# Query tiles behind the keys' product, norms from PSUM, a sigmoid unit ahead of the expert loop, and later gate transposes

## The diff under test

TensorE's program for a unit puts all four query tiles behind "xk", one of them ahead of the keys' sum and three behind it. ScalarE's relu follows that order. The norms' first product reads the query tile from PSUM and applies relu itself, and the bank of a query tile is claimed by the norms' first product, not by ScalarE's relu. A sigmoid-weighted unit (Silu) on one column stands ahead of the expert loop. The transposes of the gate weights move from ahead of the first unit's keys to behind them, and ScalarE's copy of their result moves too.

```diff
 # routing, TensorE's slots
-            (0, "S"): [("rx", 0), ("rx", 1), ("rx", 2), ("rx", 3), ("gw", 0)],
+            (0, "S"): [("rx", 0), ("rx", 1), ("rx", 2), ("rx", 3)],
+            (0, "B"): [("gw", 0)],
...
 # routing, ScalarE
+        elif at == (0, "A"):
+            self.kernel.rsqrt(act, ...)
+        elif at == (0, "B"):
             act.wait_ge(self.gw_ps, 1)
             nc.scalar.activation(self.gw[:, :, :], self.tile("gw", 0)..., ACT.Copy).then_inc(self.gw_done, 1)
-            act.wait_ge(self.vec_in, 96)
             nc.scalar.activation(self.triR[:, :], self.tri, ACT.Copy).then_inc(self.rounded, 1)
-        elif at == (0, "A"):
-            self.kernel.rsqrt(act, ...)
...
 # linear attention, TensorE's order in a unit
-                    + [("qt", u - 1)] * late + side.pe("B", u) + [("q", u, 0), ("q", u, 1)] + [("m", u - 1)] * late + side.pe("C", u)
-                    + [("xk", u), ("q", u, 2), ("q", u, 3)] + side.pe("D", u) + [("ks", u)] + side.pe("E", u) + [("o", u - 1)] * late + side.pe("F", u))
+                    + [("qt", u - 1)] * late + side.pe("B", u) + [("m", u - 1)] * late + side.pe("C", u)
+                    + [("xk", u)] + side.pe("D", u) + [("q", u, 0), ("ks", u), ("q", u, 1), ("q", u, 2), ("q", u, 3)] + side.pe("E", u) + [("o", u - 1)] * late + side.pe("F", u))
...
+            if kind == "q":
+                return sig.norm_done, 4 * TB * u + 4 * i + 1
...
 # ScalarE
-                    relu_q(u, 0)
-                    relu_q(u, 1)
                     if u > first:
                         finish_m(u - 1)
                     side.act(act, u, "C")
                     ...                              # xk_hi
-                    relu_q(u, 2)
-                    relu_q(u, 3)
                     for n in weights_at(u, "D"):
                         weights(n)
                     side.act(act, u, "D")
+                    relu_q(u, 0)
                     wait(act, sig.ks_ps, 1, u, 1)
                     wait(act, sig.norm_done, 4 * TB, u, 0)
                     nc.scalar.activation(ksum[:, :], tile("ks", u), ACT.Copy).then_inc(sig.ksum_done, 1)
+                    for t in range(1, TB):
+                        relu_q(u, t)
...
 # VectorE, norms
-                    nc.vector.tensor_tensor(qk[:, :], q[:, t, :], ksum[:, :], ALU.mult).then_inc(sig.norm_done, 1)
+                    nc.vector.scalar_tensor_tensor(qk[:, :], tile("q", u, t), 0.0, ksum[:, :], ALU.max, ALU.mult).then_inc(sig.norm_done, 1)
...
 # the expert loop
+        first_silu = sb(mem, "ex_first_silu", [P, 1], F32)
...
                 act.wait_ge(cleared_last, 1)
+
+                nc.scalar.activation(first_silu[:, :], fetched[:, U - 1, 0:1], ACT.Silu)
                 with act.Fori(0, STEPS // U) as it:
```

More of the change, by code:

```diff
@@ L334, in act @@
             self.squares(act, 3)
+        elif at == (0, "A"):
+            self.kernel.rsqrt(act, None, self.ve[:, :], self.sd[:, :], None, None, self.act_done, self.dve_done, 1)
+        elif at == (0, "B"):
             act.wait_ge(self.gw_ps, 1)
             nc.scalar.activation(self.gw[:, :, :], self.tile("gw", 0)[:, 0:C * E].rearrange("p (c e) -> p c e", c=C), ACT.Copy).then_inc(self.gw_done, 1)
-            act.wait_ge(self.vec_in, 96)
             nc.scalar.activation(self.triR[:, :], self.tri, ACT.Copy).then_inc(self.rounded, 1)
-        elif at == (0, "A"):
-            self.kernel.rsqrt(act, None, self.ve[:, :], self.sd[:, :], None, None, self.act_done, self.dve_done, 1)
         elif at == (0, "D"):
@@ L895, in freed @@
             kind, u, i = key
-            per = {"k": (sig.k_lo, TB), "kv": (sig.kv_lo, 1), "qt": (sig.qs_lo, PAIRS), "q": (sig.q_done, TB), "m": (sig.m_lo, 2),
+            per = {"k": (sig.k_lo, TB), "kv": (sig.kv_lo, 1), "qt": (sig.qs_lo, PAIRS), "q": (sig.norm_done, 4 * TB), "m": (sig.m_lo, 2),
                    "xk": (sig.xk_lo, C), "ks": (sig.ksum_done, 1), "o": (sig.o_added, C)}
+            if kind == "q":
+                return sig.norm_done, 4 * TB * u + 4 * i + 1
             return (per[kind][0], per[kind][1] * u + i + 1) if kind in per else side.freed(key)
```

## The computation

```
xn = layernorm(x)
# linear attention, 32 heads of 64
q, k, v = relu(xn @ Wq), relu(xn @ Wk), xn @ Wv
kv      = k^T v                               # per head
norm    = clip(q . sum_s(k), 1e-6)            # per row and head
lin     = ((q @ kv) / norm) @ Wo + bo
# grouped attention, 16 query heads, 4 key heads, rotary, causal softmax
h   = xn + softmax(mask(q2 k2^T)) v2 @ wo
# routed experts: 32, top 4, and one shared
xf  = rmsnorm(h) * ln2
p   = softmax(xf @ gate^T); sel = top4(p + bias); cw = normalised p[sel]
moe = sum_e cw_e * (silu(xf @ weg_e) * (xf @ weu_e)) @ wed_e
shared = (silu(xf @ wsg) * (xf @ wsu)) @ wsd
out = x + lin + h + moe + shared
```

## Baseline

| | us |
|---|---|
| time, median of 3 runs (1495.24 to 1500.98) | 1499.97 |
| the profiled execution, its own time | 1504.94 |
| its span in the trace | 1502.9 |
| TensorE busy | 1312.3 (87%) |
| VectorE busy | 1115.6 (74%) |
| ScalarE busy | 848.8 (56%) |
| GpSimd busy | 666.3 (44%) |

### One profiled run, no edit

One profiled execution on the slowest core, in us unless ns is written; L12 is line 12 of the kernel. 1 busy time (PEld: TensorE's weight loads), 2 busy tenths in 40 slices (PEclk: granted clock), 3 DMA queues, 4 the chain that ended last, 5 costly groups with the idle time before them and its releaser, 6 DMA issues. The chain is left out here.

```text
span 1502.9 us, 25273 instructions
## 1 busy us (share of the span) xinstructions
PE 1312.3 (87%) x7593; PEld 1138.3 (76%) x7593; DVE 1115.6 (74%) x2302; ACT 848.8 (56%) x1900; POOL 666.3 (44%) x730
## 2 busy tenths in 40 slices
PE   3899989997999899959996899489999878988995
PEld 3788868886888688847785788388888867777884
DVE  7687878877888788836588875477777747877785
ACT  3677766776777677734442333188999933333331
POOL 2455555654555555521111366555555534433331
PEclk8899999999999999989998999789999988998997
DMA  5000000000696200031001132189999942231113
GB/s 173 19 15 1 1 26 15 1 2 19 263 339 192 72 1 1 1 123 57 28 1 42 35 111 97 60 289 312 310 311 311 310 155 89 67 95 50 50 53 122
DMA packets 102633, 158.54 MB, mean 105 GB/s; under 512 B 11232, under 2 KB 58752, under 8 KB 102528
## 3 DMA queue, kind: packets, MB, share of 16 engines
q1 hardware_dynamic: 94080, 138.37, 27.7%
q0 software_dynamic: 6144, 16.79, 3.5%
q10 hardware_dynamic: 2304, 2.10, 0.4%
HBM read 101.63 MB, written 68.55 MB: 113 GB/s over the span
## 5 line engine op out<-in xcount | busy, mean ns | idle before, releaser
L1402 POOL TENSOR_TENSOR gqa_prob<-gqa_prob,gqa_rinv 128x128 f32<-128x128 f32 (+3 forms) x260 | 213.6, 852 | 214.8 <-DVE gqa_rinv L1594 214.8
L959 POOL TENSOR_TENSOR lin_q<-lin_q,lin_rn 128x512 f32<-128x512 f32 x64 | 69.0, 1079 | 313.5 <-DVE lin_rn L1068 313.1
L1455 ACT ACTIVATE gqa_prob<-ps,gqa_nmax 128x128 f32<-128x128 f32 (+3 forms) x260 | 133.9, 528 | 67.6 <-DVE gqa_nmax L1566 67.6
L1395 POOL TENSOR_TENSOR gqa_t<-gqa_swap,sinr 128x512 f32<-128x512 f32 x80 | 103.9, 1300 | 74.2 <-ACT gqa_swap L1441 73.4
L1566 DVE CUSTOM_DVE_ANT_0 ps<-ps,mask 128x128 f32<-128x128 f32 (+3 forms) x260 | 119.4, 519 | 18.8 <-PE ps L114 18.5
L112 PE MATMUL ps<-lin_w_hi,xT_hi 128*128 128x512 f32 x256 | 109.2, 426 | 7.9 <-PEq L1798 5.5
L1847 POOL TENSOR_TENSOR ex_wd_lo<-ex_fetched,ex_wd_hi 128x256 fp32r<-128x256 f32 x76 | 67.9, 893 | 105.2 <-ACT ex_wd_hi L1867 105.2
L112 PE MATMUL ps<-gqa_k_hi,gqa_q_hi 128*128 128x128 f32 (+3 forms) x260 | 90.9, 350 | 24.0 <-DVE gqa_q_lo L1588 15.1
L112 PE MATMUL ps<-ex_x_hi,ex_wgu_hi 128*128 128x256 f32 x304 | 93.4, 307 | 17.2 <-DVE ex_x_lo L1887 17.2
L1604 DVE TENSOR_TENSOR gqa_pT_lo<-ps,gqa_pT_hi 128x512 fp32r<-128x512 f32 (+1 forms) x198 | 106.0, 586 | 0.3 <-ACT gqa_pT_hi L1465 0.3
L113 PE MATMUL ps<-lin_w_lo,xT_hi 128*128 128x512 f32 x256 | 105.8, 413 | 0.0
(11 more groups left out here) (287 smaller groups left out, 4412.0 us busy)
## 6 DMA issues: line engine op xcount, KB each, us to landing
ex_fetched<-expert_weights SPq DMA_DIRECT2D x79, 384.0 KB, 4.6
ex_rows<-expert_rows SPq DMA_DIRECT2D x80, 256.0 KB, 4.3
expert_out<-ex_y SPq DMA_DIRECT2D x76, 256.0 KB, 4.1
expert_rows<-cos_sin SPq DMA_DIRECT2D x36, 512.0 KB, 8.0
expert_weights<-in_weg SPq DMA_DIRECT2D x32, 128.0 KB, 2.8
expert_weights<-in_weu SPq DMA_DIRECT2D x32, 128.0 KB, 2.8
expert_weights<-in_wed SPq DMA_DIRECT2D x32, 128.0 KB, 2.9
x<-in_x SPq DMA_DIRECT2D x4, 512.0 KB, 5.5
```

Of the source, the lines that this page charges most:

```text
L959: nc.gpsimd.tensor_tensor(at, at, rn[:, t, :].unsqueeze(2).to_broadcast([P, GH, LIN_D]), ALU.mult).then_inc(sig.qn_done, 1)
L1395: nc.gpsimd.tensor_tensor(t2[:, r % 2, :], swap[:, r % 2, :], sinr[:, batch * S:(batch + 1) * S], ALU.mult).then_inc(t2_done.sem, 1)
L1402: last = nc.gpsimd.tensor_tensor(at, at, rinv[:, n % 2, i:i + 1].to_broadcast([P, (i + 1) * P]), ALU.mult)
L1455: nc.scalar.activation(prob[:, n % 2, off[i]:off[i + 1]], score(n, i), ACT.Exp, bias=nmax[:, n % 2, i:i + 1], scale=-1.0, accum_out=rsum[: ...
```

## Measured

Faster: a run takes 5.0% less time than it did.

The kernel after the change takes 1424.28 us (median of 4 runs, 1423.04 to 1426.90). The kernel before, run beside it, takes 1500.47 us. The ratio is 0.950, with a 95% interval from 0.9472 to 0.9527. The forecast was 1453 us, with a range from 1430 to 1482: the direction was right, and the gain of 76 us was 29 us larger than forecast.

The account below looks back on a forecast made before the run. The prediction took DMA engines to bound the expert loop, TensorE the linear parts, with VectorE's routing holding most of the first. Its sum was 1500 - 17 - 20 + 2 - 6 - 6 = 1453 us, 1430 to 1482 in 8 of 10.

Parts of the forecast that it names:

- -17 us for the loop: Expert loop: 19 iterations, 11.8 us each, were to take 0.9 us less apiece, -17 us.
- -18 for the second linear half: Second linear half: -20 us for the scaled-query wait, +2 us for one query tile fewer ahead of the key sums.
- -12 for the first: First linear half: -6 us from the wait for late small loads moving behind the first keys, -6 us from shorter norms.
- both table loads leave the loop, and only one stays ahead of it: Expert loop: the sigmoid unit in front removes two loads per iteration, 38 of 1.28 us in all; one stays ahead.
- the DMA engines' busy share of 0.94 holds an iteration near 11.1 us: Expert loop: DMA engines, 0.94 busy at 304 GB/s, let an iteration shrink from 11.8 to 11.1 us for certain.
- the wait for the scaled queries in the second half would all but go: Second linear half: some 4 us more TensorE work covers a 2.5 us wait a unit, 20.5 us in all.
- this is worth 20 us less 2: Second linear half: -20 us for the vanished scaled-query wait, +2 us for less work hiding the last split.
- the loss of one query tile ahead of the keys' sum costs 2 us: Linear parts: one query tile, not two, stands ahead of the key sums to hide the last split, +2 us.
- the first linear half is held by VectorE's routing and gains only 6 us besides the start: First linear half: VectorE's routing chain holds the rest of it; shorter norms give -6 us.
- TensorE waiting little in both halves: Both linear parts: TensorE sets the time and waits little; no size given for this claim.
- the later gate transposes give 6 us: Start of the first linear half: the 10.2 us wait for late small loads moves behind the first keys, -6 us.
- query banks held until the norms' read could stall the next keys: Linear units: with loads staying, stalls of about 2 us in 16 units end near 1510 us; slower by over 0.5%: 0.03.

## Looking back

### Why the prediction was right in direction and too small in size

The main cause of the 76 us is the order of the query tiles, which alone on the kernel before is worth 38.1 us. TensorE had 14.2 us of work between the keys' sum and the transposes of the scaled queries, and VectorE and GpSimd needed 15 to 18 us to scale them; three query tiles in between add 4.1 us of work, and the wait goes. With all four query tiles put ahead of the keys' sum in the kernel after, the kernel took 27.8 us more. Two more parts come to it. The sigmoid unit ahead of the expert loop, alone, is worth 21.9 us. The norms' product read from PSUM is worth 16.8 us; this is what the kernel after loses when the product reads SBUF again. The three sum to 76.8 us, where the kernels differ by 77.1 us in those runs (1501.4 to 1424.3). What the later gate transposes are worth, 3.5 us by the medians, the runs do not resolve. The forecast had -17 us for the loop, -18 for the second linear half and -12 for the first; the traces show -22.7, -31.4 and -27.4 us. All three terms were too small.

- **That both table loads leave the loop, and only one stays ahead of it: right.** 38 loads of 1283 ns became one. The 37 that went are 47 us of ScalarE's time; preparation and loop became 22.7 us shorter, since TensorE sets the loop's time from there on. The Trainium skill, page "ScalarE: Activation LUTs", section "What ACT_TABLE_LOAD costs", gives a load about 1283 ns, which this trace confirms, and about 1380 ns of draining besides, which it does not: an operation ends at 993.35 us, the load runs from 993.37 to 994.65 us, and the next operation starts at 994.67 us.
- **That the DMA engines' busy share of 0.94 holds an iteration near 11.1 us, so that 0.9 of its 11.8 us go: wrong, the first failed step.** An iteration fell to 10.6 us, with TensorE busy for 49.8 of 50 us and the DMA engines moving 344 GB/s. With the sigmoid unit alone the kernel gained 21.9 us and not 17. The share of 0.94 was no limit: bytes per second rose by 11% in that kernel (311 to 346) while the share rose to 0.99. The next limit may be near, though: ScalarE now waits 15.9 us in 100 for weights to land, and did not before.
- **That the wait for the scaled queries in the second half would all but go, because three query tiles now stand behind the keys' sum: right in cause.** It went from 20.5 to 4.6 us. With the order alone the second half is 27.5 us shorter; with all four tiles moved ahead of the keys' sum in the kernel after, it is 16.5 us longer again (248.6 to 265.1) and the kernel takes 1452.1 us.
- **That this is worth 20 us less 2: wrong, a term too small.** The sum counted the idle time of one named wait and left out the clock. TensorE's busy time for the same 1232 matmuls fell by 11.1 us too, at a granted clock of 0.98 and not 0.93. Filling four long waits of the kernel before with matmuls raised the clock of that half from 0.93 to 0.97, so the waits are what lowers it. Yet the kernel's time did not change measurably (ratio 0.9998). So the busy time that a higher clock saves does not come off the kernel's time by itself; how much of the 11.1 us counts here, where the other waits went as well, no run shows.
- **That the loss of one query tile ahead of the keys' sum costs 2 us: too large.** TensorE has no wait at the keys' sum in the second half, and two in the first, 1.6 us in all.
- **That the first linear half is held by VectorE's routing and gains only 6 us besides the start: wrong, the largest miss.** It gained 27.4 us: 15.2 from the order, since its transposes waited for scaled queries (7.8 us), for outputs added (`accT`, 6.4 us) and for `lin_kv_lo` (10.1 us) too, where one wait of 5.7 us is left after; and 12.4 from the cheaper product. Each of the two is from one trace, good to some 3 us. With all four query tiles ahead of the keys' sum this half loses 12.7 us again, so the work in front of the transposes counts in this half too. The forecast had TensorE waiting little in both halves; it was idle for 54 of 318 us in this one. The product's price from PSUM came out as forecast (691 and not 684 ns), but the price to compare it with was its mean over both halves, 1144 ns. In the first half it was 1350 ns, because 24 of its 32 executions start beside a scaling of GpSimd and take 1.57 us, where only 9 of 32 do so in the second half.
- **That the later gate transposes give 6 us: wrong in size.** The first keys start at 665.1 and not 672.8 us, but TensorE then waits 7.8 us for the routing's row factors. With the transposes put back ahead of the keys that wait is 4.0 us and the wait for the small loads 10.4 us again, and the kernel takes 3.5 us more, which the runs do not resolve.
- **That query banks held until the norms' read could stall the next keys: it did not happen.** TensorE's waits in the second half have 1.4 us once for split keys, and none for a query bank.

So the direction was right for the reasons given, that the loads leave and that the query tiles cover the wait. The steps that failed made every gain too small: a busy share was taken for a rate limit, one wait in one half was taken for all of the order's effect, a mean over two halves was taken for the price in one, and busy time at a lower clock was left out.

### What to carry to other kernels

Measure a wait against the work in front of it: here the chain from the keys' sum to the scaled queries took 15 to 18 us and TensorE had 14.2 us of work for it, and an order that moves 4.1 us of independent work between the two was worth more (38.1 us) than the cheaper product in the chain (16.8 us). Take the price of an operation from the stage in which it is on the path (1350 ns), not from its mean over the kernel (1144 ns), and look at the busy time that runs at a lower clock behind a wait, but do not count on it: with four long waits filled it came off the engine's busy time and not measurably off the kernel's time. In a loop on ScalarE that mixes functions of two tables, look for table loads that repeat in every iteration: one operation of the right function ahead of the loop took away 37 of 38.

### What the runs showed of the hardware

VectorE's product of two SBUF operands of 128x512 took 0.69 us while GpSimd was idle, and 1.57 us when GpSimd's scaling began beside it. So it is in all 64 executions of the kernel before: the 33 that start within 0.03 us of a scaling take 1.56 to 1.58 us, the 31 others 0.68 or 0.69 us, among them those beside GpSimd's issue of a gather. The timeline of VectorE before the change; GpSimd's operation starts at 1333.70 us:

```profile
1331.77 0.69 DVE L1060 TENSOR_TENSOR lin_qk<-lin_q,lin_ksum 128x512 f32<-128x512 f32 x1
...
1333.72 1.57 DVE L1060 TENSOR_TENSOR lin_qk<-lin_q,lin_ksum 128x512 f32<-128x512 f32 x1
```

With one operand from PSUM it took 680 to 694 ns in all 64 cases, beside GpSimd or not. The Trainium skill, page "GPSIMD Engine Reference", section "1. Specifications", says that GpSimd's way to SBUF is shared with VectorE and contended by VectorE instructions with two SBUF inputs; the trace agrees, 1.57 against 0.69 us. GpSimd's own operation barely changed (1.04 to 1.06 us), so the whole loss fell on VectorE. Its clip of the norms, 128x8 in place in SBUF, shows a loss too: 0.17 us alone and 1.68 us when it started at 1340.30 us, ending at 1341.98 us, just behind a scaling that ran from 1340.89 to 1341.94 us. This loss stays after the change.

A short wait of TensorE (0.8 us and then 0.6 us, in the ordinary units of the second half before) left the granted clock at 1.00. Behind the waits of 3.8 to 5.0 us it fell: to 0.52 from 1250 to 1255 us, to 0.50 from 1382 to 1387 us, to 0.53 from 1472 to 1477 us, close to the lower of its two levels (1.2 of 2.4 GHz), and to 0.66 from 1350 to 1355 us, partly at that level; there a matmul's record of 512 columns lasts 0.61 to 0.63 us and not 0.39 us. With the norms' product on SBUF a single wait of 2.6 us had 0.51 and 0.50 behind it.
